# VectorE order at the ends of two down pairs, and what transposing DMAs wait for, in an eight-core transformer layer

**Profile.** The page is one execution under the profiler, slowest core; times in us unless marked ns, Lnnn a source line. Parts: engine busy times, 40 slices in busy tenths (PEclk is TensorE's granted clock), DMA queues, the critical chain, the costliest instruction groups (busy, mean ns, idle before and its releaser), DMA issues.

```text
span 1145.4 us, 16925 instructions; the slowest of 8 cores (1136.8 to 1145.4 us)
## 1 busy us (share of the span) xinstructions
PE 1099.2 (96%) x5736; PEld 517.9 (45%) x5736; DVE 713.6 (62%) x973; ACT 576.9 (50%) x575; POOL 287.1 (25%) x351
## 2 busy tenths in 40 slices
PE   5898999999999999999999999999999969999998
PEld 2553444444444445444445444444444424444443
DVE  3648937799759898277755335528975533346553
ACT  1375899767567679666797454302214301123300
POOL 0361111555643421011443340001000220000243
PEclk9898999999999999999999999999999989999999
DMA  9999787778787868867684775673221672220773
GB/s 279 327 224 278 258 274 266 249 254 264 258 295 267 266 235 282 279 241 250 213 295 142 257 227 183 147 179 115 74 74 38 138 174 92 74 74 1 147 147 110
DMA packets 104196, 227.64 MB, mean 199 GB/s; under 512 B 55856, under 2 KB 55856, under 8 KB 91824
## 3 DMA queue, kind: packets, MB, share of 16 engines
q0 software_dynamic: 24976, 137.94, 37.1%
q1 hardware_dynamic: 70976, 72.89, 22.6%
q10 hardware_dynamic: 8160, 15.73, 4.1%
HBM read 188.83 MB, written 29.36 MB: 190 GB/s over the span
## 4 chain that ended last, share of the span: by engine, by line
PE 80%; DMA 7%; POOL 4%; issue 4%; ACT 3%; DVE 1%; SPq 0%; POOLq 0%; ACTq 0%; DVEq 0%
PE psA L1014 19%; PE psA L1026 19%; PE psC L990 7%; PE psA L1057 6%; PE psC L1057 6%; PE psA L917 5%; PE psA L890 4%; PE psA L928 2%; PE psA L1048 2%; PE psC L1048 2%; PE psA L954 2%; POOL stg L372 2%; DMA stg<-wg_r 2%; DMA ut<-scr_tu 1%; DMA xd<-scr_x 1%
## 5 line engine op out<-in xcount | busy, mean ns | idle before, releaser
L1014 PE MATMUL psA<-gt,qx 128*128 128x512 fp8e4 x1024 | 244.9, 382 | 10.7 <-DVE x2l L2273 8.6
L1026 PE MATMUL psA<-ut,qx 128*128 128x512 fp8e4 x1024 | 242.9, 380 | 0.0
L1526 ACT ACTIVATE sg<-psA,sclg 128x512 f32<-128x512 f32 x128 | 87.6, 686 | 303.8 <-PE psA L1014 297.9
L2148 DVE SCALAR_TENSOR_TENSOR h<-psA,sclu,sg 128x512 f32<-128x512 f32 x128 | 95.9, 750 | 175.1 <-PE psA L1026 152.3
L1014 PEld LDWEIGHTS psA<-gt,qx 128*128 128x128 bf16 x1024 | 99.8, 98 | 130.0 <-issue 14.9
L1026 PEld LDWEIGHTS psA<-ut,qx 128*128 128x128 bf16 x1024 | 100.3, 98 | 121.0 <-issue 2.4
L917 PE MATMUL psA<-xn_fm,qx 128*128 128x512 bf16 x512 | 116.1, 385 | 8.2 <-ACT S_sb L1435 5.4
L372 POOL TENSOR_SCALAR stg<-stg,wm,wnm 128x2048 f32<-128x2048 f32 x48 | 99.0, 2064 | 36.7 <-DVE ws L2125 11.6
L1442 ACT ACTIVATE stg<-stg 128x2048 f32<-128x2048 f32 x48 | 91.4, 1906 | 10.1 <-DMA stg<-wg_r 10.1
L2154 DVE TENSOR_REDUCE hm<-h 128x1 f32<-128x1024 f32 x64 | 78.1, 1220 | 6.6
L917 PEld LDWEIGHTS psA<-xn_fm,qx 128*128 128x128 bf16 x512 | 50.1, 99 | 69.1 <-issue 13.1
(11 more groups left out here) (187 smaller groups left out, 1519.1 us busy)
## 6 DMA issues: line engine op xcount, KB each, us to landing
stg<-wg_r POOLq DMA_DIRECT2D x32, 1024.0 KB, 7.7
stg<-wu_r POOLq DMA_DIRECT2D x32, 1024.0 KB, 6.9
stg<-wd_r POOLq DMA_DIRECT2D x32, 1024.0 KB, 7.5
gt<-scr_tg SPq DMA_DIRECT2D x17, 512.0 KB, 6.8
ut<-scr_tu SPq DMA_DIRECT2D x17, 512.0 KB, 8.2
xs<-x SPq DMA_DIRECT2D x16, 512.0 KB, 15.5
x2r<-x SPq DMA_DIRECT2D x16, 512.0 KB, 6.6
scr_x<-x2r SPq DMA_DIRECT2D x16, 512.0 KB, 5.8
```

The costliest lines, as they stand in the source:

```text
L1014: mm = e.matmul(psA[cc % 2][:, 0:512], qx[:, c, ic, :], gt[i][:, ic * 512:(ic + 1) * 512], start=(ic == 0), stop=(ic == NE - 1))
L1026: mm = e.matmul(psA[cc % 2][:, 512:1024], qx[:, c, ic, :], ut[i][:, ic * 512:(ic + 1) * 512], start=(ic == 0), stop=(ic == NE - 1))
L1526: e.activation(out=sg[cc % 2][:], in_=psA[cc % 2][:, 0:512], func=AF.Silu, bias=0.0, scale=sclg[:, c:c + 1]).then_inc(a_sg, 1)
L2148: e.scalar_tensor_tensor(out=h[cc][:, oc * 512:(oc + 1) * 512], in0=psA[cc % 2][:, 512:1024], scalar=sclu[:, c:c + 1], in1=sg[cc % 2][:], ...
```

**Starting point.**

| | before |
|---|---|
| median of three runs (lowest, highest) | 1169.6 us (1148.94, 1322.12) |
| time of the profiled execution | 1146.98 us |
| its span on the slowest core (all cores) | 1145.4 us (1136.8 to 1145.4) |
| granted TensorE clock, mean of each core | 0.987 to 0.991 |
| TensorE matmul busy | 1099.2 us, 96% |
| VectorE busy | 713.6 us, 62% |
| ScalarE busy | 576.9 us, 50% |
| GpSimd busy | 287.1 us, 25% |
| share of the chain that ended last | TensorE 80%, DMA 7%, GpSimd 4%, issue 4%, ScalarE 3%, VectorE 1% |

**Computes.**

```python
def _act_quant(x):
    scale = 127.0 / jnp.clip(jnp.max(jnp.abs(x), axis=-1, keepdims=True), 1e-05)
    xq = jnp.clip(jnp.round(x * scale), -128.0, 127.0) / scale
    return x + jax.lax.stop_gradient(xq - x)
def _weight_quant(w):
    scale = 1.0 / jnp.clip(jnp.mean(jnp.abs(w)), 1e-05)
    wq = jnp.clip(jnp.round(w * scale), -1.0, 1.0) / scale
    return w + jax.lax.stop_gradient(wq - w)
def _bitlinear(x, w):
    return jnp.einsum('bsi,oi->bso', _act_quant(x), _weight_quant(w))
...
x = x + _L0_attn_ref(_layernorm(x, axis=-1), ...)      # attention, top 32 of 2048 scores
# feed-forward, 1024 -> 4096 -> 1024, gate * up goes through _act_quant again
gate = jax.nn.silu(_bitlinear(x, w_gate))
up = _bitlinear(x, w_up)
return _bitlinear(gate * up, w_down)
```

**Change tried.** Two things. `k_trans` waited, from group 2 on, until all seven products of the pair whose tiles it overwrites were done. It now waits for the last product that reads the half tile it overwrites: the third product for the first half of the pair's first tile, together with the last `a_sum` of that pair, which reads it too, the sixth for its second half, and for the second tile the seventh and the fifth. The order of the transposes on the queue stays. And VectorE's calls are reordered: at the end of pairs 1 and 3, `h_out(g, 1, 1)` goes from before `seed` to behind the last `a_sum`; at the end of pair 1, `h_out(2, 3, 1)` goes from between `y_part(1, 1)` and `y_part(1, 2)` to behind the third `gate_times_up` of group 3, and the last two `y_part` stand ahead of the first `gate_times_up`.

```diff
                 if g == 1:
                     e.wait_ge(p_dn, cc + 1)
                 else:
-                    e.wait_ge(p_ds, 7 * (2 * (g - 2) + cc // 2 + 1))
+                    n = 2 * (g - 2) + cc // 2
+                    e.wait_ge(p_ds, 7 * n + ((3, 6), (7, 5))[cc % 2][hf])
+                    if (cc % 2, hf) == (0, 0):
+                        e.wait_ge(v_sa, 5 * n + 5)
                 e.dma_start_transpose(out=k_fm[cc][:, 16 * hf:16 * hf + 16, :], in_=kq[hh % 3][:]
                                       ).then_inc(d_kt[hh % 3], 16)
...
             y_part(0, 3)
-            h_out(2, 1, 1)
             seed(1)
             a_sum(1, 3)
             a_sum(1, 4)
+            h_out(2, 1, 1)
             h_out(2, 2, 0)
             y_part(1, 0)
             h_out(2, 2, 1)
             h_out(2, 3, 0)
             y_part(1, 1)
+            y_part(1, 2)
+            y_part(1, 3)
+            for i in range(0, 3):
+                gate_times_up(3, 0, i)
             h_out(2, 3, 1)
-            y_part(1, 2)
-            gate_times_up(3, 0, 0)
-            y_part(1, 3)
-            for i in range(1, 4):
-                gate_times_up(3, 0, i)
+            gate_times_up(3, 0, 3)
...
             y_part(2, 3)
-            h_out(3, 1, 1)
             seed(3)
             a_sum(3, 3)
             a_sum(3, 4)
+            h_out(3, 1, 1)
             h_out(3, 2, 0)
```

**Effect.** New time over old: 0.9887, so faster.

The changed kernel took 1147.8 us in the median of six runs (1136.79 to 1213.16); the kernel before took 1170.86 us in its six (1148.94 to 1322.12). Both medians are pulled up by disturbed runs, so the comparison leaves those out: the ratio is 0.9887, with a 95% interval of 0.986 to 0.9913. The change makes the kernel 1.1% faster. In a second timing the ratio was 0.9889 (0.9857 to 0.9922).

The account below looks back on a forecast made before the run. The prediction took TensorE, 96% busy, to bound the kernel. It subtracted the 10.9 us lost where group 3 begins from 1149 us, the lower of the measured runs, giving 1138 us, range 1132 to 1156.

Parts of the forecast that it names:

- The base: Whole kernel: the forecast started from 1149 us, the lower of the measured runs, which agrees with the profiled execution.
- the sum: Whole kernel: 1149 us less the 10.9 us lost where group 3 begins, giving 1138 us.
- The gap: From pair 1's end to group 3's second gate: TensorE loses 10.9 us, which the change should recover.
- The tail: From pair 3 to pair 5: 48.35 us for 14 products, 3.45 us each, without a gap, so no gain.
- The half tiles written later: End of pairs 1 and 3: the write moves by about 2.5 us, many microseconds before a product or sum reads it.
- The way to be slower: Tile 1's later second-half write delays its transpose, holding the first gate; transposes hit loads, starving a tail product: 1155 us.

**Why the prediction was wrong on the size of the change and right on the stall it removes.**

**The base was mis-sized.** The prediction gave 1138 us. Read against the median that was shown, 1169.6 us, that is a fall of 31.6 us or 2.7%; measured on comparable runs it is 1.13% (0.87 to 1.40%). Only 10.9 us of the 31.6 came from the sum. The other 20.7 us is the step from the median to the lowest run, 1149 us, which the change has nothing to do with. Against that lowest run the sum says 10.9 / 1149 = 0.95%, inside the measured interval. The failed step is the choice of the base: a change should be forecast as a difference or ratio against the runs it is compared with, and carried over to whatever median is quoted. What the mechanism speaks of is met by the profiled executions: 1146.98 us before and 1136.82 us after, though that this difference of 10.2 us is so near 10.9 is in part luck: the cores of one execution lie 9 us apart.

**The gap, the main cause, was read rightly.** The main cause of the measured gain is that TensorE no longer stands still where group 3 begins. The prediction said that from the end of pair 1 to the second gate 10.9 us were lost, because the third output part of pair 1, for which the first gate waited, stood on VectorE behind a write that waited for a transpose, and because the second gate waited for the fourth part. (Pair 1 is the down projection that precedes group 3, the last four row tiles; its output parts have to be read out of PSUM before the gate matmuls of group 3 may write there.) Measured, that stretch went from 14.26 us (mean of eight cores) to 3.29 us on every core: 10.97 us. The waits were shown separate by moving the fourth output part alone, which took 2.2 us off: 6.7 us first wait, 1.9 us second, 2.3 us of matmuls at the lower clock. In the kernel before the granted clock of TensorE is 0.50 from 930 to 934 us, the level of 1.2 GHz, after 6.74 us in which TensorE did nothing, and eight matmuls took 3.57 us there in place of 1.89. In the mean of the 10 us around it is 0.66; after the change it is 1.00, 2.4 GHz:

```profile
925.00:935.00 10.00, 4.40 (x11) 1.61 (x12) 1.89 (x2) 0.62 (x1) 0.58 (x1) 0.66 1.07 216
```

```profile
925.00:935.00 10.00, 10.00 (x48) 4.56 (x47) 2.11 (x3) 2.06 (x3) 1.06 (x2) 1.00 1.06 292
```

(First the kernel before, core 7, then the changed one, core 5. The columns are the stretch, its length, the busy time of TensorE, its weight loads, VectorE, ScalarE and GpSimd with their counts, the granted clock, the DMA share and GB/s.)

**What each half does was not seen.** The prediction let both halves of the change work on the gap. Either one alone closes most of it: VectorE's order alone brings the stretch to 3.29 us, the new waits alone to 5.84 us. With the order alone, though, a new wait appears, for a weight load. The weights of group 3 come block by block, one block for four gates and ups, and the loads of the second and third block go out right behind the stretch that was shortened. With only the last write moved the kernel gained 0.53% and 0.65% in two timings, not 1.1%, because up to five of eight cores then waited 0.3 to 9.3 us for one of these loads. They were held up by the transposes that waited for the end of pair 1; the worst load took 20.5 us, where 11.3 us were there for it. Issuing the second block's load early, with the old waits kept, gave 0.96%, and no core waited for either load; the new waits for pair 1's tiles alone gave 0.97%, with the two loads landing in 5.3 to 11.7 us and one wait of 0.5 us. So beside the moved write the new waits bring about the other half of the gain, by leaving one transpose beside each load, and not by the way that the prediction named. The intervals of these ratios overlap a little; that the waits went with either edit is what shows the cause. The timing of VectorE's whole new order with the old waits, 0.9898 with an interval of 0.9839 to 0.9956, is too wide to say more; its trace has waits for the third block's load, 1.4 and 6.6 us on two cores. Before the change the loads had been protected by the very stall that was removed: the second block's was issued 10.5 to 11.0 us after the end of pair 1, not 2.4 us, with three of the four transposes already landed.

This agrees with the Trainium skill, DMA: Bandwidth & Descriptors, section "Issuing engines are not separate DMA queues": transfers started by ScalarE, SyncE or GpSimd end up on the same 16 DMA engines and interleave there. The load is issued by ScalarE and the transposes by SyncE, and the load took 6.4 to 6.9 us in the kernel before and up to 20.5 us with only the last write moved.

**The tail gained nothing, as said.** From the second gate to the end there are 207.15 us before and 207.16 after on the slowest core. The half tiles written later at the end of pairs 1 and 3 cost nothing there.

**The way to be slower did not occur, but half of it did.** The prediction feared that a later write holds a later one ahead of the output parts: that wait came, 2.2 to 3.0 us over the cores, and ended before the pair did. It also feared transposes colliding with loads and starving TensorE. In the changed kernel the collision cost 0.5 us on one core of sixteen traced. In the kernels without the new waits it cost up to 9.3 us, and it starved gates of group 3, not products of the tail.

**What stays open.** At the end of pair 1 the cores of one run lie 7 to 17 us apart in the traces, in the kernel before (9.0 us) as in the others, and TensorE has no wait of over 0.3 us in the pairs themselves in the traces read. This scatter comes from earlier, from code that no kernel here changed, and it is likely what makes the intervals wide. Its cause was not tested. The moves of the half-tile writes at the end of pairs 1 and 3 were not tested by themselves either; a kernel without them had the whole gain within the interval.

**What to carry to other kernels.**

When a stall is removed, ask what it had been hiding: here the load behind it was then issued 8.1 to 8.6 us sooner after pair 1 and met transposes that had landed before it went out as long as the stall was there. On an in-order engine, put the work that frees the bottleneck's buffers ahead of work that waits for a slow transfer, and let a transfer wait for the last reader of what it overwrites, so that transfers don't all become ready at one moment next to a load with little slack. Forecast a change as a ratio against comparable runs, not as a number from the lowest run set beside a median.

**What was not expected of the hardware.**

A transpose of one half tile (128 x 2048, bf16, SBUF to SBUF) landed 4.3 to 4.5 us after its issue when alone. The second of four that stood together after pair 1, with a weight load beside them, took 9.7 to 21.4 us, and the longest of all took 24.7 us, in the kernel with VectorE's order alone. A load of 512 KB took 4.3 to 5.2 us in the kernel before where no transpose was left (the third block's), 6.4 to 6.9 us beside the last of four, and 20.5 us at worst. In one run of one kernel the wait for such a load was nothing on three cores and 9.3 us on another, and as the metric takes the slowest core, a collision on one core in eight costs the whole chip.
